# First maxima by halves of the keys among the products of v and of half of the next q; k's rotation issued on two queues; the rest of q in pair 0

## The chip, the cores and the metric

The kernel runs on one Trainium2 chip with 8 NeuronCores. Each core has one of the 8 images of the batch and runs the same program; the cores do not talk to each other. The metric is the device time of the slowest core in microseconds (us). A core has TensorE (PE; its weight loads PEld), VectorE (DVE), ScalarE (ACT), GpSimd (POOL) and SyncE (SP), each with an instruction queue of its own. They wait for one another through semaphores only.

## What is computed

An image has N = 1024 tokens of C = 768 channels and 12 heads of 64. The reference, cut to what matters:

```python
x = x + attention(group_norm(x, 32 groups))
# attention:
qkv = x @ qkv_w + qkv_b                       # (1024, 768) @ (768, 2304)
q, k = rope(q), rope(k)                       # t * cos + rot_half(t) * sin, half = 32 of 64 channels
attn = softmax((q * 64 ** -0.5) @ k.T)        # 12 heads, 1024 x 1024 each
out = (attn @ v) @ proj_w + proj_b
```

Everything is fp32. The kernel splits an operand into a high part (rounded to fp32r) and a low part (the remainder), and makes a product as high*high + high*low + low*high.

## The kernel before

**Layout.** Channels lie on partitions, tokens along the free axis. `Q` is 512 tokens, so there are two halves of tokens. Heads are handled in 6 pairs (128 channels each). For a pair, q, k and v each take 2 halves x 18 matmuls of 128x512 (`PROD` = 6 channel tiles x 3 kinds), in `product`, line 996.

**Ahead of pair 0.** After the group norm TensorE makes q, k and v of pair 0 (lines 1121 to 1130: for each step i both halves, into the PSUM banks `first_banks`), then both halves of pair 1's q "ahead" into `st[:, 0]` and `st[:, 1]` (lines 1135 to 1142). Among the second half's products stand the *first maxima*: for four blocks of 128 queries and two halves of 512 keys, a matmul of q_hi and k_hi into one of the two banks of `by` (`y_job`, line 1101), which VectorE reduces to a maximum (`maximum`, line 825). A bank of `by` is used again when VectorE has read it. Then come the transposes of v, a row with the negative maxima (line 1107), which ScalarE copies to `qb` (line 649), and the first two score tiles.

ScalarE evacuates q, k and v from PSUM, both halves of each (line 703), and makes q_hi and k_hi (`round_qk`, line 636). SyncE rotates k by 32 channels: four transfers of 32x512 for each half (`rotate`, line 350). VectorE makes the rotary of q and k, three passes a half (lines 906, 907 and 810), each with the remainder after it (`qk_lo`, line 814), and the order of its stage is

```python
            for n, o in enumerate("qk"):
                for half in range(HALVES):
                    ...
                    rope_add(0, o, half)
                if o == "q":
                    qk_lo(0, o)
            for i in range(8):
                if i == 4:
                    qk_lo(0, "k")
                maximum(("max", 0, 0, 0, i))
```

so the remainder of q, which needs q_hi, stands ahead of the rotary of k. SyncE then spreads the parts of q and k to the tiles that the scores read (`qa`, `qb`, `ka`, `kb`; `spread`, line 364).

**The loop over pairs.** A pair has 32 tiles (2 heads x 2 halves of queries x 8 blocks of 128 keys). In tile i TensorE makes the scores of tile i + 2 (lines 1058 and 1059), maxima and sums (`Y_PLAN`), some products of the *next* pair's q, k and v, and the values of tile i (lines 1071 and 1077). ScalarE takes the exponential twice (lines 611 and 612), VectorE the low part of P (line 804), GpSimd the sums and the rotary products. The order is written by hand: `X_PLAN` says for each tile which of q, k, v, which half and how many of its 18 products; `FIRST_X_PLAN` is the same for pair 0, without q. All of these go through one PSUM bank, `bx`, in the order `X_ORDER`; a half starts when the one before has been read, and its evacuation by ScalarE (`evacuate`, line 625) stands in the tile of its last product. Splits of weights (`split_w`, lines 591 and 793), the rotary (`ROPE`, `ROPE_ADD`), roundings and remainders have fixed tiles.

Of the kernel before, what the change touches and what calls it, by code (L numbers as in the profile page):

```python
# [19 lines left out]
Q = 512  # L20
HALVES = N // Q
# [18 lines left out]
FIRST_X_PLAN = {  # L40
# [4 lines left out]
}  # L45
# [13 lines left out]
def evacuations(pair):  # L59

    if pair == LAST:
        return {}
    return {max(i for i, jobs in x_plan(pair).items() for j in jobs if j[:2] == (o, half)): (o, half)
            for o in "qkv" for half in range(HALVES) if (o, pair) != ("q", 0)}

# [78 lines left out]

Y_ORDER = [("max", 0, 0, 0, i) for i in range(8)] + [("row", 0, 0, 0)]
for _p in range(PAIRS):
# [4 lines left out]
Y_AT = {j: n for n, j in enumerate(Y_ORDER)}  # L151

X_ORDER = [("tr", 0, 0)]
for _p in range(PAIRS):
    if _p < LAST:
        _next = [(o, _p + 1, half) for o in "qkv" for half in range(HALVES)]

        if _p == 0:
            _next = _next[HALVES:]
        X_ORDER += [_next[0], ("tr", _p, 1), *_next[1:], ("tr", _p + 1, 0)]  # L160
# [14 lines left out]
def build(nc, xT, wqkv, bqkv, ropeT, wp, bp, out):  # L175
# [12 lines left out]
    with ExitStack() as ctx:  # L188
# [85 lines left out]
        first_banks = {"q": [st[:, 0], st[:, 1]], "k": [st[:, 2], bx[:]], "v": [u1[:], u2[:]]}  # L274
        ahead_banks = [st[:, 0], st[:, 1]]
        last_sum_bank = y_bank(("sum", LAST_UNIT))[0]
# [23 lines left out]
        add_done = {o: sem(f"add_{o}_done") for o in "qk"}  # L300
        qkhi_done = {o: sem(f"{o}hi_done") for o in "qk"}
        qklo_done = {o: sem(f"{o}lo_done") for o in "qk"}
        set_load = [{o: sem(f"set{h}_{o}_load") for o in "qk"} for h in range(2)]
# [27 lines left out]
        block = ctx.enter_context(nc.Block())  # L331

        @block.sync
        def _(sp):
# [5 lines left out]
            def rotate(e, o, half):  # L340

                if e == 0:
                    sp.wait_ge(first_free, "qk".index(o) * HALVES + half + 1)
                else:
                    before, count = ("k", e - 1) if o == "q" else ("q", e)
                    sp.wait_ge(*((ahead_free, half + 1) if (o, e) == ("q", 1) else (x_free, X_AT[o, e, half] + 1)))
                    sp.wait_ge(add_done[before], HALVES * count + half + 1)
                cut = slice(half * Q, half * Q + Q)
                for to, src in ((0, 32), (32, 0), (64, 96), (96, 64)):
                    sp.dma_start(turned(e, o)[to:to + 32, cut], raw[o][src:src + 32, cut]).then_inc(rot_load[o][half], 16)  # L350
# [236 lines left out]
        def _(act):  # L587
# [5 lines left out]
            def split_next(o, e, free):  # L593
                act.wait_ge(w_load, 16 + 16 * (W_AT[o, e] - 2))

                if free is None:
                    act.wait_ge(first_done, "qk".index(o) + 1)
                elif free == ("q", 1, 1):
                    act.wait_ge(ahead_done, HALVES)
                else:  # L600
                    act.wait_ge(x_done, X_AT[free] + 1)
                split_w(o, e, w_raw[:], w_hi[:, W_BUF[o] * C:W_BUF[o] * C + C])
# [97 lines left out]
            for n, o in enumerate("qkv"):  # L700
                act.wait_ge(first_done, n + 1)
                for half in range(HALVES):
                    a.activation(raw[o][:, half * Q:half * Q + Q], first_banks[o][half], ACT.Identity,
                                 bias=bias[:, 0, n:n + 1]).then_inc(first_free, 1)
                if o == "q":
                    split_next("q", 1, None)
                if o == "k":
                    round_qk(0, "q")
                    round_qk(0, "k")

            for h in range(2):
                act.wait_ge(set_load[h]["q"], SET["q"])
            for half in range(HALVES):
                act.wait_ge(ahead_done, half + 1)
                a.activation(raw["q"][:, half * Q:half * Q + Q], ahead_banks[half], ACT.Identity,
                             bias=bias[:, 1, 0:1]).then_inc(ahead_free, 1)
                if half == 0:
                    split_next("k", 1, None)
            act.wait_ge(pad_done, 4)
# [61 lines left out]
        def _(dve):  # L781
# [39 lines left out]
            def maximum(job):  # L821
# [5 lines left out]
                if i == 7:  # L827

                    dve.wait_ge(y_free[bank], n_before + 1)
                    bank, n_before = y_bank((*job[:4], 6))  # L830
                    dve.wait_ge(y_free[bank], n_before + 1)
# [69 lines left out]
            dve.wait_ge(dve_setup, DVE_SETUP)  # L901
            for n, o in enumerate("qk"):
                for half in range(HALVES):
# [6 lines left out]
                if o == "q":  # L910
                    qk_lo(0, o)
            for i in range(8):
                if i == 4:
                    qk_lo(0, "k")
                maximum(("max", 0, 0, 0, i))
            v_lo(0, 0)
            split_next("k", 1)
            p_low(0, 0)
            p_low(0, 1)

            for p in range(PAIRS):
# [65 lines left out]
        def _(pe):  # L987
# [56 lines left out]
            def scores(p, i):  # L1044
                u, k = divmod(i, KT)
                h, half, n = u // HALVES, u % HALVES, p * TILES + i
                if k == 0:
# [4 lines left out]
                    bank, n_before = y_bank(("row", p, h, half))  # L1052
                    pe.wait_ge(y_free[bank], n_before + 1)
                if n >= ST:

                    pe.wait_ge(lo_done, n - ST + 1)
# [30 lines left out]
            def y_job(j):  # L1087
# [4 lines left out]
                if j[0] == "max":  # L1092
# [3 lines left out]
                    queries, keys = (hi["q"][0:D, :], hi["k"][0:D, :]) if early else (qa[h][:], ka[h][:])  # L1096
                    if i == 0 and (half == 0 or (e, h) == (0, 0)):
                        for o in "qk":
                            pe.wait_ge(*((qkhi_done[o], e + 1) if early else (set_load[h][o], (e + 1) * SET[o])))
                    qt, kh = half * 4 + i // 2, i % 2  # L1100
# [20 lines left out]
            for n, o in enumerate("qkv"):  # L1121
                for i in range(PROD):
# [5 lines left out]
                    for half in range(HALVES):  # L1128
                        m = product(o, 0, i, half, first_banks[o][half])
                m.then_inc(first_done, 1)  # L1130

            pe.wait_ge(wlo_done, W_AT["q", 1] + 1)

            pe.wait_ge(first_free, HALVES)
            for half in range(HALVES):
                for i in range(PROD):
                    if half and i % 4 == 2:

                        for j in Y_ORDER[i // 4 * 2:i // 4 * 2 + 2]:
                            y_job(j)  # L1140
                    m = product("q", 1, i, half, ahead_banks[half])
                m.then_inc(ahead_done, 1)
            transpose_v(0, 0)
            y_job(Y_ORDER[8])
            pe.wait_ge(ahead_free, HALVES)
            pe.wait_ge(pad_done, 6)
# [101 lines left out]
```

## Time and profile before

| what | value |
|---|---|
| time, median of 3 runs | 531.07 us (530.38 to 531.15) |
| the profiled execution's own time | 531.23 us |
| its span, slowest core (core 3) | 529.5 us (cores 525.3 to 529.5) |
| busy share of the span | PE 90%, DVE 79%, PEld 70%, POOL 68%, ACT 66% |
| mean granted TensorE clock, core 3 | 0.984 of full |
| chain that ended last, by engine | PE 66%, DVE 12%, issue 9%, ACT 8%, DMA 3% |

The profile is one execution on core 3, the slowest. The span runs from the first to the last instruction of that core; the time holds 1.7 us more. The busy time of TensorE counts modelled ends of pipelined matmuls, so two rows of the timeline overlap; where matmuls follow each other without a wait, the starts are about 0.23 us apart. "issue" on the chain is time in which an engine waited for nothing that the profile shows. Behind a row of the timeline stands, in brackets, the idle time of the engine before it and what ended it. The first score of pair 0 starts at 64.83 us, and that of pair 1 at 129.97.

### The profile page before, as it was taken

What the parts mean: (1) busy time and instruction counts of PE and PEld (TensorE: products, weight loads), DVE (VectorE), ACT (ScalarE), POOL (GpSimd) and SP (SyncE); (2) the same over time, 40 slices, a digit from 0 to 9 for tenths busy, and PEclk for the clock granted to TensorE, in tenths of its full rate; (3) what the DMA queues carried; (4) which work ended last, traced back from release to release, by engine and by line L of the source; (5) the groups of instructions that cost most, each with busy time, mean ns of one, the idle gap of its engine ahead of it and who ended that gap; (6) DMA issues with size and microseconds to landing.
All of it is one profiled execution on the core that took longest, in us unless ns stands there. A gap on an engine that the chain in (4) does not pass through costs nothing.

```text
span 529.5 us, 7023 instructions; the slowest of 8 cores (525.3 to 529.5 us)
## 1 busy us (share of the span) xinstructions
PE 477.8 (90%) x2086; PEld 371.6 (70%) x2086; DVE 420.1 (79%) x625; ACT 348.7 (66%) x606; POOL 360.4 (68%) x271
## 2 busy tenths in 40 slices
PE   0399999989999999999899999999999728999997
PEld 0288578666887777887778877788777416877785
DVE  5666579988788988779888898878898798575665
ACT  0442368878778687877788697777877928454630
POOL 5100039997769998698998599986989964535620
PEclk9999999999999999999999999999999958999999
DMA  8626721330622335214324235062145632200006
GB/s 208 199 59 141 177 71 30 81 81 21 151 70 71 87 74 121 79 40 121 71 61 110 71 89 121 21 150 70 42 107 172 132 127 107 72 4 1 20 12 238
DMA packets 24229, 48.72 MB, mean 92 GB/s; under 512 B 9344, under 2 KB 9344, under 8 KB 24192
## 3 DMA queue, kind: packets, MB, share of 16 engines
q1 hardware_dynamic: 24192, 48.28, 35.3%
q8 instruction: 17, 0.28, 0.2%
q14 instruction: 20, 0.16, 0.1%
HBM read 19.80 MB, written 3.19 MB: 43 GB/s over the span
## 4 chain that ended last, share of the span: by engine, by line
PE 66%; DVE 12%; issue 9%; ACT 8%; DMA 3%; POOL 1%; SPq 1%; ACTq 0%; DVEq 0%; POOLq 0%
PE bx L996 16%; PE by L1101 7%; PE bx L1014 7%; PE u L1077 6%; PE st L1058 6%; PE st L1059 6%; PE u L1071 6%; PE st L996 4%; DVE maxes L825 3%; DMA att<-xT 2%; ACT st L612 2%; DVE p_lo L804 2%; DVE raw_k L810 2%; PE by L1107 2%; PE st L1014 2%
## 5 line engine op out<-in xcount | busy, mean ns | idle before, releaser
L611 ACT ACTIVATE p_hi<-st 128x512 fp32r<-128x512 f32 x192 | 114.9, 598 | 86.7 <-PE st L1059 84.5
L804 DVE TENSOR_TENSOR p_lo<-st,p_hi 128x512 fp32r<-128x512 f32 x192 | 130.7, 683 | 22.6 <-ACT st L612 21.8
L528 POOL TENSOR_TENSOR acc<-acc,p_hi 128x512 f32<-128x512 f32 x92 | 126.5, 1396 | 27.8 <-ACT p_hi L611 23.1
L825 DVE TENSOR_REDUCE maxes<-by 128x1 f32<-128x512 f32 x192 | 124.7, 683 | 25.3 <-PE by L1101 25.2
L612 ACT ACTIVATE st<-st 128x512 f32<-128x512 f32 x192 | 114.5, 596 | 0.0
L523 POOL TENSOR_TENSOR acc<-p_hi 128x512 f32<-128x512 f32 x46 | 62.9, 1386 | 49.3 <-ACT p_hi L611 49.3
L1077 PE MATMUL u<-p_lo,vs 128*128 128x512 f32 x192 | 77.9, 406 | 5.2 <-DVE p_lo L804 3.7
L1071 PE MATMUL u<-p_hi,vs 128*128 128x512 f32 x192 | 77.7, 405 | 1.5 <-issue 1.5
L1058 PE MATMUL st<-qa,ka 128*128 128x512 f32 x192 | 76.2, 397 | 2.6 <-ACT qb L649 2.6
L1101 PE MATMUL by<-ka,qa 128*128 128x512 f32 x184 | 65.2, 408 | 13.6 <-DVE maxes L825 13.1
L1059 PE MATMUL st<-qb,kb 128*128 128x512 f32 x192 | 75.7, 394 | 0.0
L996 PE MATMUL bx<-xn_hi,w_hi 128*128 128x512 f32 x174 | 68.5, 394 | 0.2 <-DVE w_lo L793 0.2
L996 PE MATMUL bx<-xn_lo,w_hi 128*128 128x512 f32 x174 | 68.3, 392 | 0.0
L996 PE MATMUL bx<-xn_hi,w_lo 128*128 128x512 f32 x174 | 68.2, 392 | 0.0
L1101 PEld LDWEIGHTS by<-ka,qa 128*128 128x128 f32 x184 | 35.0, 190 | 28.5 <-DVE maxes L825 20.8
L1077 PEld LDWEIGHTS u<-p_lo,vs 128*128 128x128 f32 x192 | 36.7, 191 | 18.4 <-DVE p_lo L804 7.6
L541 POOL TENSOR_TENSOR sum_lo<-acc_sum,sum_hi 128x512 fp32r<-128x512 f32 x23 | 31.1, 1351 | 22.1 <-ACT sum_hi L677 21.8
L1058 PEld LDWEIGHTS st<-qa,ka 128*128 128x128 f32 x192 | 36.4, 190 | 11.8 <-issue 4.7
L1071 PEld LDWEIGHTS u<-p_hi,vs 128*128 128x128 f32 x192 | 36.6, 191 | 9.6 <-issue 3.2
L1059 PEld LDWEIGHTS st<-qb,kb 128*128 128x128 f32 x192 | 36.4, 189 | 8.0
L996 PEld LDWEIGHTS bx<-xn_hi,w_hi 128*128 128x128 f32 x174 | 32.7, 188 | 8.6 <-ACT raw_k L625 0.7
L996 PEld LDWEIGHTS bx<-xn_hi,w_lo 128*128 128x128 f32 x174 | 32.7, 188 | 7.1
(211 smaller groups left out, 802.8 us busy)
## 6 DMA issues: line engine op xcount, KB each, us to landing
w_raw<-wqkv SPq DMA_DIRECT2D x16, 384.0 KB, 3.7
ka<-k_hi SPq DMA_DIRECT2D x24, 256.0 KB, 4.3
att<-xT SPq DMA_DIRECT2D x6, 512.0 KB, 9.4
rot<-raw_q SPq DMA_DIRECT2D x48, 64.0 KB, 2.0
qa<-q_hi SPq DMA_DIRECT2D x12, 256.0 KB, 3.0
qb<-q_hi SPq DMA_DIRECT2D x12, 256.0 KB, 3.7
qa<-raw_q SPq DMA_DIRECT2D x12, 256.0 KB, 4.3
kb<-raw_k SPq DMA_DIRECT2D x12, 256.0 KB, 4.4
```

The source lines that it names most:

```text
L523: m = g.tensor_tensor(acc[:, j], p_hi[:, j], p_hi[:, 2 + j], ALU.add)
L528: m = g.tensor_tensor(acc[:, j], acc[:, j], p_hi[:, 2 * r + j], ALU.add)
L611: a.activation(p_hi[:, k], st[:, n % ST], ACT.Exp, scale=SCALE).then_inc(hi_done, 1)
L612: a.activation(st[:, n % ST], st[:, n % ST], ACT.Exp, scale=SCALE).then_inc(exp_done, 1)
L804: v.tensor_tensor(p_lo[:, n % (KT // 2)], st[:, n % ST], p_hi[:, i % KT], ALU.subtract).then_inc(lo_done, 1)
L825: v.tensor_reduce(maxes[:, i // 2, i % 2:i % 2 + 1], by[:, bank], AX.X, ALU.max, negate=True).then_inc(y_free[bank], 1)
L996: return t_.matmul(bank, wt[:, t * P:t * P + P], xt[:, t * N + half * Q:t * N + half * Q + Q], start=i == 0, stop=i == PROD - 1)
L1058: t_.matmul(st[:, n % ST], ka[h][:, key], qa[h][:, qs], start=True, stop=False)
L1059: t_.matmul(st[:, n % ST], kb[h][:, key], qb[h][:, qs], start=False, stop=True).then_inc(st_done, 1)
L1071: t_.matmul(u1[:], vs[h][:, k, 0:2 * D], p_hi[:, k], start=k == 0, stop=k == KT - 1)
L1077: t_.matmul(u2[:], vs[h][:, k, D:3 * D], p_lo[:, n % (KT // 2)], start=k == 0, stop=k == KT - 1).then_inc(pv_done, 1)
L1101: m = t_.matmul(by[:, bank], queries[:, qt * P:qt * P + P], keys[:, kh * Q:kh * Q + Q], start=True, stop=True)
```

## The change

- The next pair's q is made ahead by half: only its first half, into `st[:, 2]`, with one evacuation (18 matmuls fewer there). Its second half becomes the first entry of pair 0's plan (tiles 0 to 3), and k and v move to later tiles. Of the new `FIRST_X_PLAN` the diff shows one line; counted by tiles, 0 to 13 get 54 products (46 before) and 14 to 29 get 36 (26 before).
- The first maxima are ordered by halves of the keys: first the four query blocks with keys 0 to 511, then with keys 512 to 1023. Two pairs of them stand among the last products of v, two among those of the half q.
- k_hi is made in two halves, each when VectorE has added that half's rotary, with a semaphore for the first.
- Of k's four rotation transfers per half SyncE issues two, and ScalarE issues the other two behind its evacuation of that half.
- ScalarE's split of k's next weights comes ahead of its wait for q's copies, VectorE's behind the first two low parts of P.

```diff
 FIRST_X_PLAN = {
-    0: [("k", 0, 9)], 1: [("k", 0, 3)], 2: [("k", 0, 1)], 3: [("k", 0, 5)], 4: [("tr", 0, 1)], 6: [("k", 1, 6)],
+    0: [("q", 1, 11)], 1: [("q", 1, 2)], 2: [("q", 1, 2)], 3: [("q", 1, 3)], 4: [("tr", 0, 1)],
...
-            for o in "qkv" for half in range(HALVES) if (o, pair) != ("q", 0)}
+            for o in "qkv" for half in range(HALVES) if (o, pair, half) != ("q", 0, 0)}
...
-Y_ORDER = [("max", 0, 0, 0, i) for i in range(8)] + [("row", 0, 0, 0)]
+Y_ORDER = [("max", 0, 0, 0, i) for i in (0, 2, 4, 6, 1, 3, 5, 7)] + [("row", 0, 0, 0)]
...
+EARLY = {("v", 14): Y_ORDER[0:2], ("v", 16): Y_ORDER[2:4]}
...
-        ahead_banks = [st[:, 0], st[:, 1]]
+        ahead_bank = st[:, 2]
...
+        ROTATIONS = ((0, 32), (32, 0), (64, 96), (96, 64))
...
-                for to, src in ((0, 32), (32, 0), (64, 96), (96, 64)):
+                for to, src in ROTATIONS[:2] if (e, o) == (0, "k") else ROTATIONS:
                     sp.dma_start(turned(e, o)[to:to + 32, cut], raw[o][src:src + 32, cut]).then_inc(rot_load[o][half], 16)
...
                     a.activation(raw[o][:, half * Q:half * Q + Q], first_banks[o][half], ACT.Identity,
                                  bias=bias[:, 0, n:n + 1]).then_inc(first_free, 1)
+                    if o == "k":
+                        cut = slice(half * Q, half * Q + Q)
+                        act.wait_ge(first_free, HALVES + half + 1)
+                        for to, src in ROTATIONS[2:]:
+                            a.dma_start(turned(0, o)[to:to + 32, cut], raw[o][src:src + 32, cut]).then_inc(rot_load[o][half], 16)
...
                     round_qk(0, "q")
-                    round_qk(0, "k")
-
+                    for half, done in enumerate((khi0_done, qkhi_done["k"])):
+                        cut = slice(half * Q, half * Q + Q)
+                        act.wait_ge(add_done["k"], half + 1)
+                        a.copy(hi["k"][:, cut], raw["k"][:, cut]).then_inc(done, 1)
+
+            split_next("k", 1, None)
...
-            for half in range(HALVES):
-                act.wait_ge(ahead_done, half + 1)
-                a.activation(raw["q"][:, half * Q:half * Q + Q], ahead_banks[half], ACT.Identity,
-                             bias=bias[:, 1, 0:1]).then_inc(ahead_free, 1)
-                if half == 0:
-                    split_next("k", 1, None)
+            act.wait_ge(ahead_done, 1)
+            a.activation(raw["q"][:, 0:Q], ahead_bank, ACT.Identity, bias=bias[:, 1, 0:1]).then_inc(ahead_free, 1)
...
             v_lo(0, 0)
-            split_next("k", 1)
             p_low(0, 0)
             p_low(0, 1)
+            split_next("k", 1)
...
+                    if early:
+                        if i == 0:
+                            pe.wait_ge(qkhi_done["q"], 1)
+                            pe.wait_ge(khi0_done, 1)
+                        if i == 1:
+                            pe.wait_ge(qkhi_done["k"], 1)
...
                         m = product(o, 0, i, half, first_banks[o][half])
+                    if (o, i) in EARLY:
+                        for j in EARLY[o, i]:
+                            y_job(j)
...
-            pe.wait_ge(first_free, HALVES)
-            for half in range(HALVES):
-                for i in range(PROD):
-                    if half and i % 4 == 2:
-
-                        for j in Y_ORDER[i // 4 * 2:i // 4 * 2 + 2]:
-                            y_job(j)
-                    m = product("q", 1, i, half, ahead_banks[half])
-                m.then_inc(ahead_done, 1)
+            pe.wait_ge(first_free, HALVES + 1)
+            for i in range(PROD):
+                m = product("q", 1, i, 0, ahead_bank)
+                if i in (2, 7):
+                    for j in Y_ORDER[4 if i == 2 else 6:][:2]:
+                        y_job(j)
+            m.then_inc(ahead_done, 1)
```

**ScalarE, from the evacuation of k to that of v** (`st` and `bx` hold k in PSUM, `recip_b` takes the rotated k). Before:

```order
L703 ACTIVATE raw_k<-st,bias 128x512
L703 ACTIVATE raw_k<-bx,bias 128x512
L636 CAST q_hi<-raw_q 128x1024
L636 CAST k_hi<-raw_k 128x1024
L703 ACTIVATE raw_v<-u,bias 128x512 x2
```

And now:

```order
L706 ACTIVATE raw_k<-st,bias 128x512
L712 DMA recip_b<-raw_k 32x512 x2
L706 ACTIVATE raw_k<-bx,bias 128x512
L712 DMA recip_b<-raw_k 32x512 x2
L639 CAST q_hi<-raw_q 128x1024
L720 CAST k_hi<-raw_k 128x512 x2
L706 ACTIVATE raw_v<-u,bias 128x512 x2
```

Four transfers now stand ahead of q_hi, two of them ahead of the second evacuation, and k_hi is two copies.

**TensorE, from the last products of v into the next q** (`u` takes v, `st` the next q, `by` the maxima). Before, behind 36 products of v and 20 of q:

```order
L996 MATMUL st<-xn_lo,w_hi 128x512
L1101 MATMUL by<-k_hi,q_hi 128x512 x2
L996 MATMUL st<-xn_hi,w_lo 128x512
L996 MATMUL st<-xn_hi,w_hi 128x512
L996 MATMUL st<-xn_lo,w_hi 128x512
L996 MATMUL st<-xn_hi,w_lo 128x512
L1101 MATMUL by<-k_hi,q_hi 128x512 x2
```

And now, behind 30 products of v:

```order
L1004 MATMUL u<-xn_hi,p_hi 128x512 x2
L1118 MATMUL by<-k_hi,q_hi 128x512 x2
L1004 MATMUL u<-xn_hi,p_hi 128x512 x2
L1004 MATMUL u<-xn_lo,p_hi 128x512 x2
L1118 MATMUL by<-k_hi,q_hi 128x512 x2
L1004 MATMUL u<-xn_hi,p_hi 128x512 x2
L1004 MATMUL st<-xn_hi,w_hi 128x512
L1004 MATMUL st<-xn_lo,w_hi 128x512
L1004 MATMUL st<-xn_hi,w_lo 128x512
L1118 MATMUL by<-k_hi,q_hi 128x512 x2
```

The first pair of maxima moved ahead by 6 products of v and 20 of q, the next pairs follow after 4, 5 and 5 products.

**TensorE in pair 0, from the scores of tile 16 on** (they are issued in tile 14; `st` takes the scores, `by` a maximum, `u` the values, `bx` the next pair's q, k and v). Before:

```order
L1058 MATMUL st<-qa,ka 128x512
L1059 MATMUL st<-qb,kb 128x512
L1101 MATMUL by<-ka,qa 128x512
L1071 MATMUL u<-p_hi,vs 128x512
L1077 MATMUL u<-p_lo,vs 128x512
L1058 MATMUL st<-qa,ka 128x512
L1059 MATMUL st<-qb,kb 128x512
L1101 MATMUL by<-ka,qa 128x512 x2
L1071 MATMUL u<-p_hi,vs 128x512
```

And now:

```order
L1069 MATMUL st<-qa,ka 128x512
L1070 MATMUL st<-qb,kb 128x512
L1118 MATMUL by<-ka,qa 128x512
L1004 MATMUL bx<-xn_hi,w_hi 128x512
L1004 MATMUL bx<-xn_lo,w_hi 128x512
L1004 MATMUL bx<-xn_hi,w_lo 128x512
L1004 MATMUL bx<-xn_hi,w_hi 128x512
L1004 MATMUL bx<-xn_lo,w_hi 128x512
L1004 MATMUL bx<-xn_hi,w_lo 128x512
L1082 MATMUL u<-p_hi,vs 128x512
L1088 MATMUL u<-p_lo,vs 128x512
```

Six products of v stand here now; before, v's first ten were done by tile 13, where k stands now.

## Rows read from the trace of the kernel before

**Rows 1.** The chain that ended last, whole span, by engine.

```profile
PE 66%; DVE 12%; issue 9%; ACT 8%; DMA 3%; POOL 1%; SPq 1%; ACTq 0%; DVEq 0%; POOLq 0%
```

**Rows 2.** Busy by stretch: bounds, length, PE, PEld, DVE, ACT, POOL, granted clock, DMA.

```profile
50.40:64.80 14.40, 13.52 (x58) 8.74 (x57) 7.17 (x12) 5.08 (x8) 0.00 (x0) 1.00 0.81 190
64.83:97.03 32.20, 31.30 (x142) 24.82 (x143) 26.94 (x43) 23.51 (x43) 22.00 (x17) 1.00 0.18 53
97.03:129.97 32.94, 30.10 (x128) 21.07 (x126) 29.51 (x44) 26.42 (x48) 28.20 (x21) 1.00 0.29 65
129.97:164.81 34.84, 34.84 (x160) 28.18 (x161) 28.47 (x47) 26.87 (x49) 26.34 (x21) 1.00 0.36 84
235.69:272.09 36.40, 33.98 (x152) 26.16 (x151) 32.68 (x45) 28.37 (x50) 33.41 (x24) 1.00 0.35 84
306.92:341.75 34.83, 33.68 (x152) 26.23 (x151) 31.38 (x45) 28.28 (x50) 33.73 (x25) 1.00 0.37 88
...
424.60:438.20 13.60, 4.33 (x12) 3.36 (x13) 13.57 (x12) 2.90 (x7) 7.46 (x6) 0.50 0.26 92
```

**Rows 3.** TensorE in order of time, first score of pair 0 and after: start, us, what.

```profile
64.83 0.47 PE L1058 MATMUL st<-qa,ka 128*128 128x512 f32 x1 [0.81 <-ACT qb L649]
...
67.09 0.47 PE L996 MATMUL bx<-xn_hi,w_hi 128*128 128x512 f32 x1 [0.21 <-DVE w_lo L793]
```

**Rows 4.** ScalarE in order of time, 42 to 66 us.

```profile
42.21 0.69 ACT L703 ACTIVATE raw_k<-st,bias 128x512 f32<-128x512 f32 x1 [5.58 <-PE bx L996]
...
43.37 1.05 ACT L636 CAST q_hi<-raw_q 128x1024 fp32r<-128x1024 f32 x1
51.36 1.05 ACT L636 CAST k_hi<-raw_k 128x1024 fp32r<-128x1024 f32 x1 [6.94 <-DVE raw_k L810]
...
64.11 0.58 ACT L649 CAST qb<-by 1x512 fp32r<-1x512 f32 x1 [0.76 <-PE by L1107]
...
65.56 0.60 ACT L611 ACTIVATE p_hi<-st 128x512 fp32r<-128x512 f32 x1 [0.27 <-PE st L1059]
```

**Rows 5.** VectorE in order of time, 44 to 60 us.

```profile
44.45 1.23 DVE L814 TENSOR_TENSOR raw_q<-raw_q,q_hi 128x1024 fp32r<-128x1024 f32 x1 [1.15 <-ACT q_hi L636]
46.76 0.69 DVE L906 TENSOR_TENSOR raw_k<-raw_k,cos 128x512 f32<-128x512 f32 x1 [1.08 <-DMA recip_b<-raw_k]
...
49.23 0.69 DVE L906 TENSOR_TENSOR raw_k<-raw_k,cos 128x512 f32<-128x512 f32 x1 [0.39 <-DMA recip_b<-raw_k]
...
50.63 0.69 DVE L810 TENSOR_TENSOR raw_k<-raw_k,recip_b 128x512 f32<-128x512 f32 x1
55.54 1.29 DVE L825 TENSOR_REDUCE maxes<-by 128x1 f32<-128x512 f32 x2 [4.22 <-PE by L1101]
...
58.52 1.22 DVE L814 TENSOR_TENSOR raw_k<-raw_k,k_hi 128x1024 fp32r<-128x1024 f32 x1
```

**Rows 6.** SyncE's queue in order of time: transfers that it issues.

```profile
42.93 4.83 SPq L350 DMA_DIRECT2D recip_b<-raw_k  x8
47.80 0.58 SPq L364 DMA_DIRECT2D qa<-q_hi  x1
...
66.97 0.33 SPq L338 DMA_DIRECT2D w_raw<-wqkv  x1
```

**Rows 7.** The chain in order of time, 42 to 64 us: start, us, what.

```profile
42.18 8.37 PE u L996 x36
50.54 4.53 PE st L996 x20
55.08 0.66 PE by L1101 x2
...
62.63 0.36 PE bx L1039 x2
...
63.42 0.60 PE by L1107 x4
```

**Rows 8.** Transfers issued between 30 and 65 us: KB each, median us to landing.

```profile
recip_b<-raw_k SPq DMA_DIRECT2D x8, 64.0 KB, 2.0
```

More of the change, by code:

```diff
@@ L158 @@
         if _p == 0:
-            _next = _next[HALVES:]
+            _next = _next[1:]
         X_ORDER += [_next[0], ("tr", _p, 1), *_next[1:], ("tr", _p + 1, 0)]
@@ L301, in build @@
         qkhi_done = {o: sem(f"{o}hi_done") for o in "qk"}
+        khi0_done = sem("khi0_done")
         qklo_done = {o: sem(f"{o}lo_done") for o in "qk"}
@@ L345, in rotate @@
                     before, count = ("k", e - 1) if o == "q" else ("q", e)
-                    sp.wait_ge(*((ahead_free, half + 1) if (o, e) == ("q", 1) else (x_free, X_AT[o, e, half] + 1)))
+                    sp.wait_ge(*((ahead_free, 1) if (o, e, half) == ("q", 1, 0) else (x_free, X_AT[o, e, half] + 1)))
                     sp.wait_ge(add_done[before], HALVES * count + half + 1)
                 cut = slice(half * Q, half * Q + Q)
-                for to, src in ((0, 32), (32, 0), (64, 96), (96, 64)):
+                for to, src in ROTATIONS[:2] if (e, o) == (0, "k") else ROTATIONS:
                     sp.dma_start(turned(e, o)[to:to + 32, cut], raw[o][src:src + 32, cut]).then_inc(rot_load[o][half], 16)
@@ L597, in split_next @@
                     act.wait_ge(first_done, "qk".index(o) + 1)
-                elif free == ("q", 1, 1):
-                    act.wait_ge(ahead_done, HALVES)
                 else:
@@ L829, in maximum @@
                     dve.wait_ge(y_free[bank], n_before + 1)
-                    bank, n_before = y_bank((*job[:4], 6))
+                    bank, n_before = y_bank(Y_ORDER[Y_AT[job] - 1])
                     dve.wait_ge(y_free[bank], n_before + 1)
@@ L901, in _ @@
             dve.wait_ge(dve_setup, DVE_SETUP)
-            for n, o in enumerate("qk"):
+            for o in "qk":
                 for half in range(HALVES):
@@ L911, in _ @@
                     qk_lo(0, o)
-            for i in range(8):
-                if i == 4:
+            for n, job in enumerate(Y_ORDER[:8]):
+                if n == 4:
                     qk_lo(0, "k")
-                maximum(("max", 0, 0, 0, i))
+                maximum(job)
             v_lo(0, 0)
-            split_next("k", 1)
             p_low(0, 0)
             p_low(0, 1)
+            split_next("k", 1)
             for p in range(PAIRS):
@@ L1053, in scores @@
                     pe.wait_ge(y_free[bank], n_before + 1)
+                if n == 2:
+                    pe.wait_ge(ahead_free, 1)
                 if n >= ST:
@@ L1096, in y_job @@
                     queries, keys = (hi["q"][0:D, :], hi["k"][0:D, :]) if early else (qa[h][:], ka[h][:])
-                    if i == 0 and (half == 0 or (e, h) == (0, 0)):
+                    if early:
[4 more added lines that the diff above has]
+                            pe.wait_ge(qkhi_done["k"], 1)
+                    elif i == 0 and (half == 0 or (e, h) == (0, 0)):
                         for o in "qk":
-                            pe.wait_ge(*((qkhi_done[o], e + 1) if early else (set_load[h][o], (e + 1) * SET[o])))
+                            pe.wait_ge(set_load[h][o], (e + 1) * SET[o])
                     qt, kh = half * 4 + i // 2, i % 2
@@ L1129, in _ @@
                         m = product(o, 0, i, half, first_banks[o][half])
+                    if (o, i) in EARLY:
+                        for j in EARLY[o, i]:
+                            y_job(j)
                 m.then_inc(first_done, 1)
             pe.wait_ge(wlo_done, W_AT["q", 1] + 1)
-            pe.wait_ge(first_free, HALVES)
-            for half in range(HALVES):
-                for i in range(PROD):
-                    if half and i % 4 == 2:
-                        for j in Y_ORDER[i // 4 * 2:i // 4 * 2 + 2]:
-                            y_job(j)
-                    m = product("q", 1, i, half, ahead_banks[half])
-                m.then_inc(ahead_done, 1)
+            pe.wait_ge(first_free, HALVES + 1)
[5 more added lines that the diff above has]
+            m.then_inc(ahead_done, 1)
             transpose_v(0, 0)
             y_job(Y_ORDER[8])
-            pe.wait_ge(ahead_free, HALVES)
             pe.wait_ge(pad_done, 6)
```

6 rows, old and new, of the table FIRST_X_PLAN are left out of this document.

## The prediction

> **What bounds the kernel now.** I read the chain of waits first, then the busy times by stretch, then the timelines of four engines between 42 and 69 us. On the chain TensorE holds 66% and VectorE 12% of the span [rows 1]: the time is mostly matmuls in a row, and where they stop it is VectorE that they wait for. The stretches show where. From 50.4 to 64.8 us (the next q and the first maxima) TensorE is busy for 13.52 of 14.40 us; over the first sixteen score tiles of pair 0 (call it A) for 31.30 of 32.20; over the second sixteen (B) only for 30.10 of 32.94, with VectorE at 29.51. In later pairs A is solid (34.84 of 34.84 in pair 1) and B is not (33.98 of 36.40 in pair 2, the longest; 33.68 of 34.83 in pair 3, the shortest) [rows 2]. So ahead of pair 0 each matmul taken away counts in full, in A nearly so, and in B there are holes that may hide a few.
>
> The timelines show what the stage ahead of pair 0 hangs on. k is ready in PSUM at 42.2 us [rows 4]; SyncE needs 4.83 us to issue its eight rotation transfers [rows 6]; VectorE ends k's rotary at 50.63 + 0.69 = 51.32 [rows 5]; k_hi ends at 52.41 [rows 4]. TensorE makes the first maxima only at 55.08, after v and 20 products of the next q [rows 7], and VectorE sits idle for 4.22 us before them [rows 5]. The row of maxima ends at 64.02 [rows 7], ScalarE's copy of it starts at 64.11 [rows 4], and the first score at 64.83 [rows 3].
>
> **The change, part by part.** *ScalarE's transfers.* Two of k's four rotation transfers per half go to ScalarE's queue, between its two evacuations of k and ahead of q_hi. No transfer is issued by ScalarE in this trace, so the price is bounded: nothing, if its sequencer issues while the engine goes on; 0.33 us, SyncE's shortest issue (a weight); 0.60 us, the same transfer on SyncE (4.83 / 8); 1.2 us, if the two queues issue in turn [rows 6, 8]. I take 0.60, since it is the same transfer. Then: k's first half is out at 42.90 [rows 4]; two issues to 44.1; second half 44.15 to 44.85; two issues to 46.05; q_hi 46.1 to 47.15 (1.05 as now), **2.7 us later** than the 44.42 of now. What is queued behind it is VectorE: the low part of q (L814, 1.23 us) waits for q_hi and stands ahead of k's rotary, so that starts at 48.4 instead of 46.76 [rows 5]. SyncE's last issue of the second half now ends at 46.05, and with 2.0 us to landing [rows 8] the data is there at 47.5 to 48.1, so the transfers' own gain (the 1.08 and 0.39 us that VectorE waits now [rows 5]) is used up. k's rotary takes 2.09 us a half (49.23 to 51.32): the first half is done at 50.5, the second at 52.5, against 51.32 for both now. The half copies of k cost 0.60 us each (a 128x512 pass [rows 4]): 51.1 and 53.1.
>
> *TensorE.* v starts at 42.18 and its 36 matmuls take 8.37 us [rows 7]; the thirtieth ends at 49.15, and there TensorE now **waits for k's first half until 51.1, 2.0 us**. From there I add 0.66 for two maxima and 0.2265 for a product (4.53 / 20) [rows 7], and let a third maximum wait until VectorE has read the first. VectorE is free at 52.5 and takes maxima 0.61 us apart and 0.68 for the last of a run (1.29 for two [rows 5]). Two maxima to 51.75, four products of v to 52.65; the next two wait for banks until 53.2 and 53.8 and end at 54.1; two of v, three of q to 55.25; two maxima to 55.9; five products to 57.05; the last two, the second behind a bank at 57.4, to 57.75; ten products to 60.0. VectorE meanwhile: four maxima to 55.05, k's low part (1.22) to 56.2, four more to 58.95, well ahead of the row. Transposes 0.80 (62.63 to 63.42) and the row 0.65 as now [rows 7]: 61.45. ScalarE's copy starts at 61.5 instead of 64.11: **2.6 us earlier**. So of the 18 products that leave (18 x 0.2265 = 4.1 us) and of the overlap of maxima with v, the new wait takes much back.
>
> *Other moves there.* SyncE has four issues fewer, but its q copies wait for q_hi (47.15) as they did for the queue (47.80 now [rows 6]): nothing. The k copies wait for k_hi's second half at 53.1 (52.41 now), behind the q copies as they are now; the low part of k is ready 3.5 us earlier than now (56.2 for 58.52 + 1.22 = 59.74 [rows 5]), so the last load that the first scores need lands near 60, 2 us ahead of them; if that cover went, the first score would pay what it is late. The evacuation of q's single half comes at 60.0, in front of the copy of the row as now, while TensorE transposes: nothing. VectorE's split of k's weights moves behind two low parts of P: k's first product moves to tile 6, so the 0.21 us that tile 0 waits for it [rows 3] goes.
>
> *Pair 0.* The other 18 products of q come in at tiles 0 to 3, k and v move back. By the plans A (tiles 0 to 13) gets 54 products instead of 46, B (tiles 14 to 29) 36 instead of 26. A: 8 x 0.2265 = 1.8 us, less the 0.90 that TensorE stands idle there now [rows 2], since those holes lie beside few products and get more: **+0.9** (0.9 to 1.8). B: 10 products are 2.3 us, and the idle time there is 2.84 us, so 0 if all hide and 2.3 if none; later pairs with 51 products in B take 34.83 to 36.40 [rows 2], the middle 35.6, which is 2.7 more for 25, 0.11 each, 1.1 for ten; VectorE, which gets no work, is busy for 29.51 there already. Between 0 and 1.1 I take **+0.6**. SyncE's rotation of q's second half now waits for tile 3's evacuation, with the q weights and k's rotation behind it; q's second half comes at tile 8 in later pairs, with the same later steps, and their A is solid, so: nothing.
>
> *Sum:* -2.6 + 0.9 + 0.6 = -1.1 us against the profiled execution's 531.23, so 530.1; the median of the runs shown is 0.16 lower, so **530.0 us**. A measurement of this kernel tells 0.2%, 1.06 us, from no change: the forecast stands on that edge.
>
> **The rule weighed.** The row shows eight issues end to end from one queue in 4.83 us, and nothing of two queues at once [rows 6]. The Trainium skill, Perfetto Trace Analysis, section DMA Instruction — HWDGE (DVE, Sync), says that an issuing DMA instruction locks the descriptor generator for its exclusive use before it configures it. If the two queues share one, that rule is the third rival below, and the sum would be 532.4 by it instead of 530.0; no row here has both queues issuing.
>
> **The rivals.** (1) *ScalarE's issues hold nothing up.* Then q_hi stays near 44.4, k's first half is copied at 48.4, TensorE does not wait at 49.15, and the same walk ends 5.0 us earlier than now: 531.07 - 5.0 + 1.5 = **527.6**. For it: issues take no engine time in the busy counts. Against: an engine takes its instructions in order here, and q_hi stands behind the four issues.
>
> (2) *Pair 0 hides nothing* of the 18 products: +4.1 - 2.6 = +1.5, **532.5**. For it: A is nearly full. Against: B's 2.84 us of idle time.
>
> (3) *One issue at a time over both queues* (slower). The eight issues run in turn, 4.83 us plus 0.7 for the evacuation between them: from 42.9 to 48.5 instead of 46.05. q_hi, k's rotary and the first maxima all come 2.45 us later still, TensorE waits 4.4 us instead of 2.0, and the 2.6 us shrink to 0.2: 531.07 - 0.2 + 1.5 = **532.4**. It decides from the issue's price on: with four issues ahead of q_hi the sum is zero at 0.88 us each and +1.06 at 1.14. Against it: nothing in the trace; for it only that the price is not seen. Its upper end is the clock: it is granted in full in every stretch of pair 0 to 3, holes of B included, and at 0.50, which is 1.2 GHz, from 424.6 to 438.2, where TensorE is busy for 4.33 of 13.60 us [rows 2]. A wait of 4.4 us lies between, and I put 0.6 us on top for it: 533.0.
>
> **How the numbers follow.** Forecast 46% (its own range 528.5, with all of pair 0 hidden, to 531.5, with an issue at 0.75 us and B at +1.5), rival 1 20%, rival 2 10%, rival 3 19%, rest 5%. The range reaches from rival 1 with 0.4 to spare to rival 3's upper end: 527.2 to 533.0. Faster by over 0.2%: rival 1 and nearly half of the forecast, 44%; within: the other half and the near ends of rivals 2 and 3, 29%; slower: the rest of these two and a little of the forecast, 27%.
>
> **What would show it.** In the changed profile: four issues on ScalarE's queue near 0.60 us each between 42.9 and 46.1; q_hi ending near 47.1; TensorE standing about 2 us in v's last products until k's first half copy; the first score near 62.2; A near 33.1 and B near 33.5 us. A q_hi that ends by 45 means rival 1; issues of 1.2 us, or q_hi after 49, rival 3; B above 35, rival 2. I am wrong altogether if k's loads land after 62, if the granted clock falls between 49 and 62, or if a later pair changes its length.

## The result: slower, and the profile after

The changed kernel takes 536.17 us (median of 5 runs) against 531.00 for the kernel before on the same chip: the ratio is 1.0085, with a 95% interval of 1.0064 to 1.0106, which is 4.5 us. The forecast was 530.0 with a range to 533.0; the result lies outside, on the slower side. Two of the five runs, at 548 us, had a lower granted clock on two cores (0.92) than the others; such runs, here and in the experiments (most of them in e5, 5 of 12), are in the medians but not in the ratios. The profiled execution took 534.21 us; its slowest core is core 6 with a span of 532.5.

First, from the profile's page, the granted clock in 40 slices of the span, and the chain that ended last (before in [rows 1]).

```profile
PEclk9998599999999999999999999999999868999999
...
PE 69%; DVE 12%; issue 9%; ACT 6%; DMA 2%; ACTq 1%; SPq 0%; POOL 0%; DVEq 0%; POOLq 0%
```

The fifth slice (53 to 67 us) is new: half the clock, in the stage ahead of pair 0. The second dip was there before. Busy times by stretch on core 6 say the same (bounds, length, then PE, PEld, DVE, ACT and POOL with their numbers of instructions, granted clock, DMA; before in [rows 2]). The stretches are the last products of v with the wait, from the first maxima to the transposes, then A and B, the first and second sixteen tiles of pair 0.

```profile
42.00:50.00 8.00, 5.87 (x26) 4.41 (x24) 3.62 (x6) 2.11 (x3) 0.00 (x0) 1.00 0.57 132
50.00:67.00 17.00, 16.61 (x36) 9.89 (x37) 7.84 (x13) 3.38 (x6) 0.00 (x0) 0.50 0.65 155
...
68.98:101.95 32.97, 32.95 (x150) 26.45 (x151) 27.21 (x43) 23.62 (x43) 22.78 (x17) 1.00 0.18 48
101.95:135.30 33.35, 31.59 (x138) 23.11 (x136) 28.38 (x44) 27.05 (x49) 27.23 (x21) 1.00 0.30 65
```

In the second stretch, 17 us, TensorE gets through only 36 matmuls and is busy for 16.61 us: it does not wait, it is slow. A is 32.97 (32.20 before) and B 33.35 (32.94).

ScalarE in order of time (before in [rows 4]); ACTq is its queue, with the transfers that it issues:

```profile
40.93 0.69 ACT L706 ACTIVATE raw_k<-st,bias 128x512 f32<-128x512 f32 x1 [4.52 <-PE bx L1004]
41.64 1.41 ACTq L712 DMA_DIRECT2D recip_b<-raw_k  x2
43.10 0.69 ACT L706 ACTIVATE raw_k<-bx,bias 128x512 f32<-128x512 f32 x1 [1.49 <-issue]
43.82 1.42 ACTq L712 DMA_DIRECT2D recip_b<-raw_k  x2
45.28 1.05 ACT L639 CAST q_hi<-raw_q 128x1024 fp32r<-128x1024 f32 x1 [1.49 <-issue]
49.62 0.62 ACT L720 CAST k_hi<-raw_k 128x512 fp32r<-128x512 f32 x1 [3.29 <-DVE raw_k L818]
...
68.26 0.58 ACT L652 CAST qb<-by 1x512 fp32r<-1x512 f32 x1 [1.00 <-PE by L1124]
```

SyncE's queue (before in [rows 6]): it issues its four beside ScalarE's.

```profile
41.64 3.32 SPq L355 DMA_DIRECT2D recip_b<-raw_k  x4
46.36 0.51 SPq L369 DMA_DIRECT2D qa<-q_hi  x1
```

VectorE in order of time (before in [rows 5]): it starts on q's low part as q_hi ends, and later it waits for TensorE.

```profile
46.36 1.23 DVE L822 TENSOR_TENSOR raw_q<-raw_q,q_hi 128x1024 fp32r<-128x1024 f32 x1 [4.28 <-ACT q_hi L639]
47.51 0.68 DVE L914 TENSOR_TENSOR raw_k<-raw_k,cos 128x512 f32<-128x512 f32 x1
...
48.90 0.69 DVE L818 TENSOR_TENSOR raw_k<-raw_k,recip_b 128x512 f32<-128x512 f32 x1
...
61.50 1.29 DVE L833 TENSOR_REDUCE maxes<-by 128x1 f32<-128x512 f32 x2 [2.29 <-PE by L1118]
```

And TensorE (before in [rows 3, 7]):

```profile
47.23 0.63 PE L1004 MATMUL u<-xn_hi,p_hi 128*128 128x512 f32 x2
50.39 1.19 PE L1118 MATMUL by<-k_hi,q_hi 64*128 64x512 f32 x2 [2.52 <-ACT k_hi L720]
...
58.83 0.63 PE L1004 MATMUL st<-xn_lo,w_hi 128*128 128x512 f32 x1
59.26 0.63 PE L1004 MATMUL st<-xn_hi,w_lo 128*128 128x512 f32 x1
...
68.98 0.47 PE L1069 MATMUL st<-qa,ka 128*128 128x512 f32 x1 [0.81 <-ACT qb L652]
```

Behind the wait the products of q start 0.43 us apart, where it was 0.2265 before (4.53 / 20 [rows 7]). From the first maxima to the first score it takes 18.59 us, where the prediction had 11.1 (51.1 to 62.2).

The cores differ by a us or two, so the table has the median of the 8 cores of each profiled execution, read from each core's timeline: from the first product of q to the first score of pair 0 ("stage"), A, B, and on how many cores the granted clock fell to 0.5 (1.2 GHz) ahead of A or in its first tiles. The experiments' rows belong to the next section; "unread" products there are extra matmuls whose result nobody uses.

| kernel | stage | A | B | clock at 0.5 | time: ratio to before, interval |
|---|---|---|---|---|---|
| before | 41.30 | 32.21 | 32.95 | no core | 1 |
| changed | 45.73 | 32.99 | 33.34 | 8 of 8, for 10 to 17 us | 1.0085 (1.0064 to 1.0106) |
| e1_one_queue | 41.31 | 32.97 | 33.35 | 4 of 8, 10 to 14 us | 1.0067 (1.0050 to 1.0083) |
| e2_fill | 39.55 | 32.97 | 33.36 | no core | 0.9990 (0.9979 to 1.0002) |
| e3_later | 37.85 | 34.23 | 33.35 | 5 of 8, 3.4 to 6.8 us | 0.9974 (0.9956 to 0.9991) |
| e4_wait_before | 46.04 | 32.26 | 32.95 | 5 of 8, 3.4 to 6.8 us | one run |
| e5_half_q_alone | 37.93 | 34.18 | 33.33 | 8 of 8, 3.4 to 6.8 us | 0.9993 (0.9979 to 1.0007) |
| e6_one_queue_later | 38.24 | 34.23 | 33.35 | 8 of 8, 3.4 us | 0.9982 (0.9970 to 0.9993) |
| e7_later_fill | 37.91 | 32.98 | 33.35 | no core | 0.9958 (0.9943 to 0.9972) |
| e8_low_early | 37.86 | 34.20 | 33.32 | 8 of 8, 3.4 us | 0.9980 (0.9967 to 0.9993) |
| e9_low_early_fill | 38.43 | 33.01 | 33.33 | 1 of 8, 3.4 us | 0.9961 (0.9946 to 0.9976) |

For the changed kernel the stage is 4.43 us longer, A 0.78 and B 0.39: 5.6 us, against 4.5 by the ratio, which is of the slowest core alone. That core differs in pair 5 too, whose first sixteen tiles took 53.04 us on core 3 before and 51.43 on core 6 now (the last section has more on it). Pairs 1 to 4 have their old length (281.67 for 281.94).

### The profile page after: what moved, and what is told of

The parts are those of the page before. It is cut to its first block, busy times and chain, and to the rows that moved or that the text cites. A ratio compares the mean times of both kernels' runs of the same rounds, so it can differ in the third digit from the quotient of the medians.

```text
span 532.5 us, 7025 instructions; the slowest of 8 cores (524.5 to 532.5 us)
## 1 busy us (share of the span) xinstructions
PE 483.6 (91%) x2086; PEld 375.9 (71%) x2086; DVE 418.8 (79%) x625; ACT 349.4 (66%) x607; POOL 359.0 (67%) x271
## 3 DMA queue, kind: packets, MB, share of 16 engines
HBM read 19.80 MB, written 3.19 MB: 43 GB/s over the span
## 4 chain that ended last, share of the span: by engine, by line
PE 69%; DVE 12%; issue 9%; ACT 6%; DMA 2%; ACTq 1%; SPq 0%; POOL 0%; DVEq 0%; POOLq 0%
PE bx L1004 17%; PE by L1118 8%; PE u L1088 7%; PE bx L1022 6%; PE st L1069 6%; PE st L1070 6%; PE u L1082 6%; PE st L1004 4%; DVE maxes L833 3%; DVE p_lo L812 3%; DMA att<-xT 2%; DVE raw_k L818 2%; PE by L1124 2%; PE st L1022 2%; ACT st L615 1%
## 5 line engine op out<-in xcount | busy, mean ns | idle before, releaser
L1004 PE MATMUL bx<-xn_hi,w_hi 128*128 128x512 f32 x180 | 71.0, 394 | 0.4 <-ACT raw_v L628 0.4
L1004 PE MATMUL bx<-xn_lo,w_hi 128*128 128x512 f32 x180 | 70.6, 392 | 0.0
L1004 PE MATMUL bx<-xn_hi,w_lo 128*128 128x512 f32 x180 | 70.6, 392 | 0.0
L1082 PEld LDWEIGHTS u<-p_hi,vs 128*128 128x128 f32 x192 | 36.7, 191 | 8.8 <-issue 2.3
L1004 PEld LDWEIGHTS bx<-xn_hi,w_hi 128*128 128x128 f32 x180 | 33.8, 188 | 9.5 <-ACT raw_k L628 1.1
L1004 PEld LDWEIGHTS bx<-xn_hi,w_lo 128*128 128x128 f32 x180 | 33.8, 188 | 7.3
```

What stands on the lines that cost most here:

```text
L1004: return t_.matmul(bank, wt[:, t * P:t * P + P], xt[:, t * N + half * Q:t * N + half * Q + Q], start=i == 0, stop=i == PROD - 1)
L1082: t_.matmul(u1[:], vs[h][:, k, 0:2 * D], p_hi[:, k], start=k == 0, stop=k == KT - 1)
```

## The experiments

The theory: TensorE stands for k's first half, the clock falls behind it, and it is the clock that costs, not the wait. The rivals: k is simply late by ScalarE's issues; the half q or the halves of k cost as such. The edits are against the changed kernel where nothing else is said, and "..." marks lines left out.

**e1_one_queue: all of k's transfers on SyncE again.**

```diff
-                for to, src in ROTATIONS[:2] if (e, o) == (0, "k") else ROTATIONS:
+                for to, src in ROTATIONS:
...
-                            a.dma_start(turned(0, o)[to:to + 32, cut], raw[o][src:src + 32, cut]).then_inc(rot_load[o][half], 16)
```

> The changed kernel with all eight rotation transfers of k on SyncE again; all else as changed. Stage = from TensorE's first product to its first score, median of the 8 cores: 41.3 us before, 45.7 changed. Theory (TensorE's wait of 2.7 us for k's first half makes its clock fall, and that costs the time): ScalarE's q_hi is early again, the wait shrinks to 0.3 to 0.6 us, the granted clock stays in full, the stage is 37.6 us and the time 528.5. Rival (first maxima by halves among v's products are dear in themselves): the clock falls all the same or the stage stays above 43 us, and the time stays above 533.

Measured: 534.09 us, ratio 1.0067. That is the time that the rival forecast, and not the 528.5 of the theory: the clock did not stay in full on all cores. k comes earlier and TensorE waits only 0.77 to 1.91 us, but the stage splits in two: 38.2 to 38.9 us on four cores with the clock full, 43.7 to 45.5 on the four where it fell, and the slowest core is one of these. The wait's row and the stretch behind it on core 0, where it fell:

```profile
49.05 0.70 PE L1113 MATMUL by<-k_hi,q_hi 64*128 64x512 f32 x2 [0.94 <-ACT k_hi L715]
```

```profile
51.00:61.00 10.00, 9.96 (x20) 5.66 (x21) 5.82 (x9) 2.11 (x4) 0.00 (x0) 0.51 1.02 235
```

and the same on core 6, where it did not:

```profile
49.84 0.70 PE L1113 MATMUL by<-k_hi,q_hi 64*128 64x512 f32 x2 [1.29 <-ACT k_hi L715]
```

```profile
51.00:61.00 10.00, 9.58 (x42) 5.92 (x41) 6.35 (x11) 3.59 (x6) 0.00 (x0) 1.00 1.00 233
```

The same 10 us hold 20 matmuls on one core and 42 on the other. One build without ScalarE's issues gives both stages, so these issues are not what makes the stage long; with them the clock fell on 8 of 8 cores, without on 4. Of the two cores shown the longer wait is on the one that stayed at full: the length of this wait alone does not decide.

**e2_fill: the change with eleven unread products where TensorE waits.**

```diff
+                    if (o, i) == ("v", 14):
+                        pe.wait_ge(first_free, 2)
+                        for _ in range(11):
+                            t_.matmul(st[:, 0], w0_v_hi[:, 0:P], xn_hi[:, 0:Q], start=True, stop=True)
```

> The changed kernel with 11 matmuls added that nobody reads, 2.5 us of them, ahead of TensorE's wait for k's first half; all else as changed, so k's first half comes as late as there. Theory (the clock): the wait's end does not move, but TensorE is busy up to it, the granted clock stays in full, and the stage falls from 45.7 to 39 us, time 530. Rival (the late k alone, without the clock): the stage stays at 45 us or above, time 534 and more.

Measured: 529.96 us, ratio 0.9990. k's first half still comes over the two queues and as late: the first maxima start 28.23 us after the first product on core 3, 27.72 on core 6 of the changed kernel. Yet the clock is full on all 8 cores and the stage is 39.55 us. TensorE on core 3, then a stretch of it:

```profile
46.30 2.71 PE L1150 MATMUL st<-xn_hi,p_hi 128*128 128x512 f32 x11
48.95 0.72 PE L1118 MATMUL by<-k_hi,q_hi 64*128 64x512 f32 x2
...
60.42 0.47 PE L1069 MATMUL st<-qa,ka 128*128 128x512 f32 x1 [0.81 <-ACT qb L652]
```

```profile
44.00:62.00 18.00, 17.19 (x74) 11.80 (x73) 11.98 (x18) 6.72 (x11) 0.00 (x0) 1.00 0.79 183
```

From the first maxima to the first score it is now 11.47 us, for the predicted 11.1 and the 18.59 of the change. More work on TensorE makes the stage 6.2 us shorter: the clock's price is shown. With the clock at full the change makes no difference that the runs can tell (-0.5 us, the interval takes in 1).

**e3_later: the maxima ahead of products 5, 10 and 15 of the half q and behind its last.**

```diff
-EARLY = {("v", 14): Y_ORDER[0:2], ("v", 16): Y_ORDER[2:4]}
+AHEAD_MAX = {5: Y_ORDER[0:2], 10: Y_ORDER[2:4], 15: Y_ORDER[4:6], 18: Y_ORDER[6:8]}
...
```

> The changed kernel with the four pairs of first maxima placed among the 18 products of q (ahead of its products 5, 10 and 15 and behind the last) instead of among v's; two queues as changed. Theory: TensorE has no wait over 0.7 us, the clock stays in full, stage 37.9 us, time 529. Rival (the transfers that ScalarE issues are what costs, clock or not): the stage stays above 41 us, time 532 and more.

Measured: 529.07 us, ratio 0.9974. The stage is 37.85 as expected, without one unread product: late k costs nothing where TensorE has other work ahead of it. But on five cores the clock falls about the first score, and A is 34.2 to 34.9 there (32.9 to 33.0 on the other three). On core 5 TensorE stands ahead of the row and of the first score; below, the first tiles' clock:

```profile
57.08 0.63 PE L1124 MATMUL by<-ident_r,neg_m 128*128 128x128 f32 x4 [0.48 <-DVE neg_m L840]
58.79 0.47 PE L1069 MATMUL st<-qa,ka 128*128 128x512 f32 x1 [1.08 <-DMA kb<-raw_k]
```

```profile
59.60:63.00 3.40, 3.40 (x10) 2.63 (x9) 2.16 (x4) 3.01 (x6) 0.00 (x0) 0.50 0.10 28
```

**e4_wait_before: the kernel before, made to wait** (the edit is against that kernel).

```diff
+                    if (o, i) == ("v", 16):
+                        pe.wait_ge(qkhi_done["k"], 1)
```

> The kernel before with one wait added: TensorE stands ahead of the last four products of v until k_hi is done, 2.8 us by the timeline of before; nothing else is changed. Theory (a wait of that size makes the clock fall): the granted clock is at half for 10 to 17 us behind it, and the stage grows by 8 to 9.5 us from 41.3. Rival (a wait costs what it lasts): the clock stays in full and the stage grows by 2.8 us at most.

Measured: 535.45 us in one run, beside 530.45 for the kernel before: with nothing but a wait added, that one run is 5 us slower. The size was missed: 8 to 9.5 on all cores were expected, but the clock fell on five only and came back after 3.4 to 6.8 us (stage 45.8 to 47.5); on the other three it stayed at full and the stage is 43.9 to 44.3, longer than the 41.3 before by about the wait. So part of the 5 us is the wait itself and part the clock. Core 1 (stayed) and core 4 (fell):

```profile
50.95 0.70 PE L996 MATMUL u<-xn_lo,p_hi 128*128 128x512 f32 x2 [2.93 <-ACT k_hi L636]
```

```profile
51.04 1.19 PE L996 MATMUL u<-xn_lo,p_hi 128*128 128x512 f32 x2 [3.19 <-ACT k_hi L636]
```

Where the clock stayed the waits were 2.93 to 3.15 us, where it fell 2.94 to 3.37. So a wait can bring the low clock, but does not always, and how long the clock stays low is not set by the wait's length alone: 3.4 to 6.8 us here, 10 to 17 behind the 2.3 to 2.5 us of the changed kernel.

**e5_half_q_alone and e6_one_queue_later: the parts that seem worth keeping.** Both leave all transfers on SyncE. e5 keeps only the half q and pair 0's plan, with k_hi in one piece and the maxima in their old order; e6 keeps the halves of k, with the maxima moved out of v. Of each edit one line, e5 and then e6:

```diff
...
+AHEAD_MAX = {9: Y_ORDER[0:2], 12: Y_ORDER[2:4], 15: Y_ORDER[4:6], 18: Y_ORDER[6:8]}
...
```

```diff
...
+AHEAD_MAX = {0: Y_ORDER[0:2], 5: Y_ORDER[2:4], 11: Y_ORDER[4:6], 16: Y_ORDER[6:8]}
...
```

> Only the half q and pair 0's new plan are kept: one queue, k_hi in one piece, the maxima in their old order, ahead of products 9, 12, 15 and 18 of the half q. Clock theory: 18 products of 0.23 us leave the stage and TensorE has nothing of k to wait for ahead of them, so from the first product to the first score it takes about 38.0 us (41.30 before: -3.3), A and B give back 1.2, the clock stays at full to the first score on all cores, and the time is 2 us below the kernel before (528.9 against 531.0). Rival (the half q itself makes it slower, in pair 0 or by its late rest): A and B give back over 3 us, and the time is not below the kernel before.

> k's transfers all on SyncE, k_hi by halves, the first maxima ahead of products 0, 5, 11 and 16 of the half q instead of among v's last products. Clock theory: k's first half is there when v ends, so TensorE does not stand, the clock stays at full up to the row of maxima, the stage takes about 36.3 us (-5.0 against 41.30), A and B give back 1.2 or, on cores where the clock falls behind the row as in the run with the later places, 2 to 3; the time is 2 to 3.8 us below the kernel before (527.2 to 529.0). Rival (the halves of k cost as such, wherever the maxima stand): the stage is not shorter than with the half q alone (38.0).

Measured: 530.62 (ratio 0.9993) and 529.33 (0.9982). e5's stage is 37.93, as expected, but the clock falls behind the row on all cores, not at none, and A takes 1.2 us of it: by the ratio the run gains 0.4 us where 2.1 were expected. e6's stage is 38.24, not 36.3, and no shorter than e5's, which is the sign that the expectation gave to its rival. But the halves of k are not what holds it: on all 8 cores the first score waits for the last load of k's low part, for 1.8 to 2.3 us, while the transfers take all 16 DMA engines' time (last but one column). Core 0:

```profile
58.95 0.69 PE L1064 MATMUL st<-qa,ka 128*128 128x512 f32 x1 [1.90 <-DMA kb<-raw_k]
```

```profile
50.00:58.90 8.90, 7.05 (x32) 4.23 (x31) 5.88 (x10) 3.48 (x6) 0.00 (x0) 1.00 1.01 238
```

**e7_later_fill: e6 with two unread products ahead of the row and three behind it** (the edit is against e6).

```diff
             transpose_v(0, 0)
+            for _ in range(2):
+                t_.matmul(st[:, 0], w0_v_hi[:, 0:P], xn_hi[:, 0:Q], start=True, stop=True)
             y_job(Y_ORDER[8])
+            for _ in range(3):
+                t_.matmul(st[:, 0], w0_v_hi[:, 0:P], xn_hi[:, 0:Q], start=True, stop=True)
```

> The run before this one, with two unread products ahead of the row of maxima and three behind it, where TensorE stands for 0.5 to 1.1 us. Clock theory: the clock is full on all cores from the first product of v to the second pair, A is 33.0 on each, and the time is 3.5 to 4 us below the kernel before (about 527). Rival (the slower first tiles come from late loads of the remainders, not from the clock): the first score comes later by the filled time (0.5 to 1 us) or A stays at 34 to 35 on some cores.

Measured: 527.39 us, ratio 0.9958 (0.9943 to 0.9972): faster than both kernels, and with e9 below the fastest version of the study (these two can't be told apart). The clock is full on all cores up to pair 5 and A is 32.98. By the ratio it gains 2.2 us, less than the 3.5 to 4 expected: e6's stage was 1.9 longer than the sum had it. The first tiles of e6 and of e7, both on core 0:

```profile
59.00:62.40 3.40, 3.40 (x8) 2.66 (x9) 0.91 (x3) 2.29 (x5) 0.00 (x0) 0.50 0.38 86
```

```profile
59.00:62.40 3.40, 2.73 (x12) 2.31 (x13) 1.38 (x2) 2.33 (x5) 0.00 (x0) 1.00 0.60 137
```

**e8_low_early and e9_low_early_fill: can the load come earlier?** Both are e6 with k's low part made behind two maxima and the maxima ahead of products 0, 4, 9 and 14; e9 adds the three unread products behind the row.

```diff
...
-                if n == 4:
+                if n == 2:
                     qk_lo(0, "k")
...
```

> As the run with one queue and the maxima ahead of products 0, 5, 11 and 16, but VectorE makes the low part of k behind two maxima instead of four, and the maxima stand ahead of products 0, 4, 9 and 14. No unread product is added. If what held up the first score there was the load of k's low part, it now lands 1.3 us earlier, VectorE has the last maximum before TensorE is through the four products and the transposes behind it, the row follows without a wait, and the first score comes about 36.7 us after the first product of v, q and k (38.2 there). If the clock falls because TensorE stands ahead of the row and of the first score, it stays at full now that only some 0.8 us ahead of the first score are left, as in the kernel before; A is 33.0 and the time 3.3 us below the kernel before (527.2). If it is the emptier matmuls themselves (the transposes and the row with their few columns), the clock falls as there and A stays near 34.2.

> The same with three unread products behind the row, where TensorE stands for about 0.8 us. Clock theory: no core has a fall up to the last pair; if the run without them has none either, the two take the same time within 0.2%; if that one has falls, this one is 1.2 us faster.

Measured: 529.35 (0.9980) and 528.12 (0.9961). The stage stays at 37.86 and 38.43, so the expected 36.7 was wrong. VectorE and TensorE of e8, core 1:

```profile
49.42 1.22 DVE L817 TENSOR_TENSOR raw_k<-raw_k,k_hi 128x1024 fp32r<-128x1024 f32 x1
```

```profile
56.24 0.66 PE L1119 MATMUL by<-ident_r,neg_m 128*128 128x128 f32 x4
58.77 0.77 PE L1064 MATMUL st<-qa,ka 128*128 128x512 f32 x1 [1.86 <-DMA kb<-raw_k]
```

The low part is ready at 50.64 and the row follows without a wait, yet the last load of it is issued only at 56.08, in its turn on SyncE's queue behind the other copies, and ends as late as in e6; the DMA engines are as full there:

```profile
50.00:58.00 8.00, 6.83 (x32) 4.29 (x31) 4.57 (x8) 2.62 (x5) 0.00 (x0) 1.00 1.02 240
```

By these waits the first score at some 38 us is held by the copies, whatever TensorE saves; no run took copies away or moved them to another queue. So e8 did not make the case that it was built for: the wait ahead of the first score was 1.3 to 1.9 us, not 0.8, and the clock fell on all cores. With products in that wait, in e9, it fell on one ahead of pair 0 and on another in pair 2 (254.7 us), where none was expected; e9 is 1.0 us faster than e8 by the ratios, for 1.2 expected. The transposes and the row alone, which e9 and the kernel before have too, do not bring the fall; whether they add to it beside a wait was not separated.

## Why the prediction was wrong

- **ScalarE's issues at 0.60 us:** nearly right. They took 0.71 (1.41 and 1.42 for two). From the start of k's evacuation q_hi ends after 5.40 us; 4.94 were predicted, 2.21 is what the kernel before has. So rival 1 falls.
- **Rival 3, one issue at a time over both queues:** not so. All eight are out within 3.6 us (41.64 to 45.24), SyncE's four beside ScalarE's, against 4.83 for eight in turn [rows 6]. The Trainium skill, Perfetto Trace Analysis, section DMA Instruction — HWDGE (DVE, Sync), puts an exclusive lock of the descriptor generator into each issue. It did not make the two queues take turns for whole issues here; ScalarE's issues took 0.11 us longer than SyncE's before, which may be its share.
- **VectorE's rotary and the half copies:** right to half a us. k's first half is copied 9.31 us after the evacuation starts, for 8.89.
- **"TensorE now waits for k's first half until 51.1, 2.0 us":** this is the step that failed. The wait was there and near its size (2.52), but it was priced by its length, with the products behind it at 0.2265 us each. The clock was at 1.2 GHz for 10 to 17 us behind it on all cores. That is 6.2 us, shown by e2; the stage, forecast 2.6 us shorter, came out 4.4 longer. With the clock at full (e2) the rest of the sum nearly holds: the stage is 1.75 us shorter, A and B together 1.17 longer, -0.6 for the forecast -1.1. The prediction had named a fall of the clock between 49 and 62 us as what would make it wrong altogether, but gave it 0.6 us, and only to the upper end of rival 3, for a wait of 4.4 us; the 0.6 was not worked out from a row, though [rows 2] has a stretch of 13.60 us at 0.50.
- **A +0.9 and B +0.6:** right, +0.78 and +0.39; rival 2 falls. Loads that the first scores need did not show in the changed kernel, but with the stage at 38 us they bind (e6, e8).

The Trainium skill, TensorE: Matmul & The Clock Gate, section HAM oscillation — how this bites in real kernels, describes a kernel in which a wait of some 3 to 5 us between groups of matmuls brings the low clock back each time. Here the low clock came behind shorter waits too (2.52 us in the changed kernel, 0.94 on core 0 of e1) and did not come behind one of 3.15 us (core 6 of e4); the measurement decides.

**What stays open:** why of two cores with the same program one keeps the clock and the other doesn't (0.94 and 1.29 us in e1, 2.93 and 3.19 in e4, with falls of 3.4 to 17 us). Where the wait was filled the clock stayed, but for one core of e9; no run tells which of the waits near by decides, nor how long the low clock lasts.

## What to carry to other kernels

A new wait on the engine that bounds the kernel is not priced by its length: ask what the clock does behind it, and price the work behind it at both levels. Work that waits on something late belongs behind work that is ready, even if that is later in the program (e3 against the change: 7.9 us of stage); where nothing is ready, some unread products can be cheaper than standing still (e2 against the change: 6.2 us). A stage shortened on one engine ends at the next bound, here the copies, and that bound should be walked too before the gain is counted.

## What the runs showed that was not expected

Times of the slowest core scatter by a cause outside the change. In pair 5 VectorE's remainder with both operands in SBUF takes 10.56 us on core 3 of the kernel before, and 0.81 on core 0 of the changed one. It is long on all 8 cores of the kernel before, on 5 of the changed one and again on all 8 in e2. The first of these, and GpSimd beside it:

```profile
422.05 10.56 DVE L856 TENSOR_TENSOR w_hi<-att,xn_hi 128x512 fp32r<-128x512 f32 x1
```

```profile
422.38 1.27 POOL L541 TENSOR_TENSOR sum_lo<-acc_sum,sum_hi 128x512 fp32r<-128x512 f32 x1
423.61 2.49 POOL L523 TENSOR_TENSOR acc<-p_hi 128x512 f32<-128x512 f32 x2
426.06 1.80 POOL L571 TENSOR_TENSOR xn_lo<-sin,xn_hi 128x768 fp32r<-128x768 f32 x1
427.82 1.80 POOL L571 TENSOR_TENSOR xn_lo<-cos,xn_hi 128x768 fp32r<-128x768 f32 x1
```

and on core 0 of the changed kernel:

```profile
424.74 0.81 DVE L864 TENSOR_TENSOR w_hi<-att,xn_hi 128x512 fp32r<-128x512 f32 x1
```

On core 3 of the kernel before, GpSimd's own passes run end to end meanwhile. TensorE stands for 10.88 us there, and that is the second dip of the clock [rows 2]. Pair 5's first half takes 45.3 to 53.0 us, by core and by run. Whether GpSimd holds VectorE up there was not tried, and on core 0 of the changed kernel its passes follow each other without a pause as well, so the cause stays open.
